# One block for the last layer unit, the second cross-attention and the router, and a reordered prologue in the first cross-attention

### What is the reference?

```python
def _L1_xattn_ref(query, keys, values, mask, Wq, bq, Wk, bk, Wv, bv, Wo, bo):
    q = _split_head(query @ Wq.T + bq)
    k = _split_head(keys @ Wk.T + bk)
    v = _split_head(values @ Wv.T + bv)
    weights = jnp.einsum('bhqd,bhkd->bhqk', q, k) * scale
    weights = jnp.where(mask == 0, jnp.float32(-1000000000.0), weights)
    weights = jax.nn.softmax(weights, axis=-2)        # over the queries
    wv = jnp.einsum('bhqk,bhkd->bhqd', weights, v)
    return wv.transpose(0, 2, 1, 3).reshape(B, -1, DIM) @ Wo.T + bo

def _L1_ffn_ref(x, w_gate, w_expert, b_expert):
    probs = jax.nn.softmax(hs @ w_gate, axis=1)
    best = jnp.argmax(probs, axis=1)
    mask = jax.nn.one_hot(best, E, dtype=jnp.int32)
    gate = jnp.sum(probs * mask.astype(probs.dtype), axis=1)
    locations = jnp.cumsum(mask, axis=0) - 1
    mask = mask * (locations < C).astype(jnp.int32)   # C = 100 tokens for one expert
    # out = gate * mask * (hs @ w_expert + b_expert)
```

### What does the change do?

The last unit's second part, the second cross-attention and the router become one block; `stage_cross1` and `stage_router` are replaced by `cross1` and `router`, whose pieces the engines of `stage_layers` call. Their tiles lie in the layers' product buffers (Q, T). Norms are taken by halves: the first half's stream is added before the last unit's filter; the second half's add, norm and query projection stand inside the attention loop; the router's first half is normalised at the loop's end. Keys and values are projected around the Hartley products of the last unit, output biases are added half by half, the table of exponentials is set after the GELUs, and the last stream copy stands behind the first exponentials. The router picks the expert from the logits, takes 1 / sum of exponentials as the gate, and does its exponential behind the choice; it has one filler instead of three. In the first cross-attention queries are projected before the second half's values, the first scores stand in front of those, and the filler is gone.

The diff, cut ("..." marks what is left out; the old stages are in the listing above):

```diff
-CROSS0_FILLERS, MOE_FILLERS, ROUTER_FILLERS = 1, 3, 3
+CROSS0_FILLERS, MOE_FILLERS, ROUTER_FILLERS = 1, 3, 1
...
+def statistics_half(dve, S, N, src, h):
+    for i in range(HB):
+        m = dve.bn_stats(S.stats[:, h, i], src[:, HB * h + i])
+    m.then_inc(N.stats, 1)
+    dve.wait_ge(N.stats, h + 1)
+    for i in range(HB):
+        m = dve.bn_aggr(S.mv[:, h, i], S.stats[:, h, i])
+    m.then_inc(N.mv, 1)
+
+
+def normalise_half(dve, S, N, src, dst, h):
+    dve.wait_ge(N.mv, h + 1)
+    dve.wait_ge(N.rstd, h + 1)
+    for i in range(HB):
+        b = HB * h + i
+        m = dve.tensor_scalar(dst[:, b], src[:, b], S.mv[:, h, i, 0:1], S.rstd[:, h, i:i + 1], ALU.subtract, ALU.mult)
+    m.then_inc(N.hat, 1)
...
+V_BANK = (1, 3)
...
                 act.wait_ge(S.in_x0, 16 * 10)
+                norm_scalar(act, S, N, 4, xT)
+                for h in range(2):
+                    act.wait_ge(qps, h + 1)
+                    act.activation(qT[:, h * HALF:(h + 1) * HALF], psum[:, 6 + h], ACT.Identity, bias=S.x0cols[:, 0:1]).then_inc(qTr, 1)
                 act.wait_ge(zero_v, NB // 2)
                 for h in range(2):
                     act.wait_ge(vps, h + 1)
...
-                        psum[:, 2 + h].rearrange("p (b r d) -> p b r d", r=XHC, d=XD), ACT.Copy).then_inc(vr, 1)
-                norm_scalar(act, S, N, 4, xT)
...
+                        psum[:, V_BANK[h]].rearrange("p (b r d) -> p b r d", r=XHC, d=XD), ACT.Copy).then_inc(vr, 1)
...
+                def v_half(h):
+                    bank = V_BANK[h]
+                    pe.matmul(psum[:, bank], S.ones[0:1, :], S.x0rows[0:1, 0, None, :].broadcast_to([1, HB, D]),
                               start=True, stop=False, skip_group_check=True)
                     for i in range(HB):
                         b = HB * h + i
-                        m = pe.matmul(psum[:, 2 + h, i * P:(i + 1) * P], S.ctxT[:, b * P:(b + 1) * P], S.x0w[:, 2],
+                        m = pe.matmul(psum[:, bank, i * P:(i + 1) * P], S.ctxT[:, b * P:(b + 1) * P], S.x0w[:, 2],
                                       start=False, stop=(i == HB - 1), skip_group_check=True)
                     m.then_inc(vps, 1)
-                keep_warm(pe, S, 7, CROSS0_FILLERS)
+
+                pe.wait_ge(S.in_x0, 16 * 10)
+                v_half(0)
                 norm_tensor(pe, S, N, 4)
                 for h in range(2):
                     pe.wait_ge(N.xT, h + 1)
                     pe.matmul(psum[:, 6 + h], S.x0w[:, 0], xT[:, h * HALF:(h + 1) * HALF], start=True, stop=True).then_inc(qps, 1)
...
+                    if n == 0:
+                        pe.wait_ge(vr if first else qTr, 2 if first else 1)
+                    if n == HB:
+                        pe.wait_ge(qTr, 2)
...
-                pe.wait_ge(vr, 2)
+                scores(0, 0, 0)
+                v_half(1)
+                scores(0, 0, XB)
                 pe.wait_ge(ones_v, 2)
-                pe.wait_ge(qTr, 2)
-                for k in range(0, XC, XB):
-                    scores(0, 0, k)
                 for n in range(NB + 1):
                     slot(n, n % 2)
...
+            for n in range(UNITS):
+                half_step(n, n - 1 if n else None, n + 1 if n + 1 < UNITS else None)
+
+        END = UNITS - 1
+        F = Flow()
+        F.xl, F.x2, F.q_out, F.absd = xl, x2, q_out, absd
+        F.early, F.late = (Q[:, h].rearrange("p a b n -> p (a b n)") for h in range(2))
+        F.work = T[:].rearrange("p a b n -> p (a b n)")
+        Y = cross1(nc, S, A, F)
+        G = router(nc, S, A, F)
...
+                rsqrt_half(pool, S, Y.N, 0)
+                rsqrt(END % 2, second_norm(END))
+                rsqrt_half(pool, S, Y.N, 1)
+                for h in range(2):
+                    rsqrt_half(pool, S, G.N, h)
...
-                dve.wait_ge(x2, UNITS)
-                for h in range(2):
-                    t = slice(HB * h, HB * h + HB)
-                    m = dve.tensor_tensor(xres[:, t], xres[:, t], xl[:, t], ALU.add)
-                m.then_inc(last, 1)
+                Y.add_stream(dve, 0)
+                Y.statistics(dve, 0)
+                Y.values(dve, 0)
+                filtered(END)
+                Y.normalise(dve, 0)
+                dve.wait_ge(p_in, END + 1)
+                statistics(END % 2, second_norm(END), in_psum(4))
+                Y.values(dve, 1)
+                Y.mask(dve)
+                dve.wait_ge(x1, END + 1)
+                normalise(END % 2, second_norm(END), in_sbuf(END % 2), hat2)
+                Y.add_bias(dve, 0)
+                Y.vector(dve, G)
+                G.vector(dve)
...
+                Y.take_keys(act)
+                Y.turned(act, 0, 2)
+                keep(END, second_norm(END), 4, p_in, x1)
+                Y.take_queries(act, 0, 3)
+                take_norm(END, second_norm(END), LW2, LB2)
+                switch(ACT.Gelu)
+                gelu(END)
+                switch(ACT.Exp)
+                Y.scalar(act, G, lambda: keep(END, None, 7, y_in, x2))
+                G.scalar(act)
...
+                Y.project_keys(pe)
+                Y.project_values(pe, 0, 3)
+                hartley(END, 1, 4)
+                Y.project_values(pe, 1, 1)
+                out(END)
+                Y.turn(pe, 0, 2)
+                bias(END, 1, 7)
+                Y.project_queries(pe, 0, 3)
+                turn(END, hat2)
+                pe.wait_ge(x1, END + 1)
+                stream(END, 7)
+                fc(END)
+                Y.first_scores(pe)
+                mproj(END, 0, 3)
+                Y.scores(pe, 1)
+                mproj(END, 3, LFB)
+                Y.tensor(pe, G)
+                G.tensor(pe)
...
+    keep, limit, kT, qT, vall = (piece(F.early, i * W, W) for i in range(5))
+    keep, limit, vall = (t.rearrange("p (b n) -> p b n", b=NB) for t in (keep, limit, vall))
+    wt, e = (piece(F.late, i * W, W).rearrange("p (j h n) -> p j h n", j=2, h=YH) for i in range(2))
+    vn, oT = (piece(F.late, 2 * W + i * 2 * D, 2 * D).rearrange("p (j d) -> p j d", j=2) for i in range(2))
+    mx, nmx, ssum, rs = (piece(F.late, 3 * W + i * 2 * YH, 2 * YH).rearrange("p (j h) -> p j h", j=2) for i in range(4))
...
+        def add_stream(dve, h):
+            dve.wait_ge(F.x2, LAST_U + h)
+            dve.tensor_tensor(xres[:, half(h)], xres[:, half(h)], F.xl[:, half(h)], ALU.add).then_inc(xa, 1)
+            dve.wait_ge(xa, h + 1)
...
+        def add_bias(dve, h):
+            dve.tensor_tensor(xres[:, half(h)], xres[:, half(h)], rows[:, 1, None, :].broadcast_to([P, HB, D]), ALU.add
+                              ).then_inc(xb, 1)
+
+        @staticmethod
+        def values(dve, h):
+            dve.wait_ge(vps, h + 1)
+            dve.tensor_tensor(vall[:, half(h)], psum[:, (3, 1)[h]].rearrange("p (b d) -> p b d", b=HB),
+                              rows[:, 0, None, :].broadcast_to([P, HB, D]), ALU.add).then_inc(vr, 1)
+
...
+            def residual(n):
+                x = xres[:, one(n), :].rearrange("p o d -> p (o d)")
+                dve.wait_ge(y_in, n + 1)
+                dve.tensor_tensor(x, psum[:, 5, 0:D], x, ALU.add).then_inc(y_out, 1)
+
+            dve.wait_ge(fl, 1)
+            dve.wait_ge(vr, 2)
+            weigh(0, 0)
+            for n in range(1, NB + 2):
+                if n < NB:
+                    weigh(n, n % 2)
+                if n == 2:
+                    Y.normalise(dve, 1)
+                if n <= NB:
+                    scale_values(n - 1, (n - 1) % 2)
+                if n == 1:
+                    Y.add_stream(dve, 1)
+                    Y.statistics(dve, 1)
+                if n == 2:
+                    Y.add_bias(dve, 1)
+                    dve.wait_ge(xb, 2)
+                if n == NB:
+                    G.normalise(dve, 0)
+                if n >= 2:
+                    residual(n - 2)
+                if n == NB - 1:
+                    dve.wait_ge(y_out, HB)
+                    G.statistics(dve, 0)
+            dve.wait_ge(y_out, NB)
+
...
+        @staticmethod
+        def project_keys(pe):
+            pe.wait_ge(in_y, 16 * 9)
+            pe.wait_ge(F.absd, LAST_U * 3 + 3)
+            pe.wait_ge(F.q_out, LAST_U * NQ + NQ)
+            for h in range(2):
+                pe.matmul(psum[:, 1 + h], w[:, 1], S.ctxT[:, h * HALF:(h + 1) * HALF], start=True, stop=True).then_inc(kps, 1)
+
+        @staticmethod
+        def project_values(pe, h, bank):
+            if h:
+                pe.wait_ge(kTr, 1)
+            for i in range(HB):
+                b = HB * h + i
+                m = pe.matmul(psum[:, bank, i * P:(i + 1) * P], S.ctxT[:, b * P:(b + 1) * P], w[:, 2], start=True, stop=True)
+            m.then_inc(vps, 1)
+
+        @staticmethod
+        def turn(pe, h, bank):
+            pe.wait_ge(kTr, 2)
+            turn_half(pe, S, Y.N, h, bank)
+
+        @staticmethod
+        def project_queries(pe, h, bank):
+            pe.wait_ge(Y.N.xT, h + 1)
+            pe.wait_ge(vr, 1)
```

(294 more changed lines are left out.)

244 lines of the change are left out of this document (28 added, 216 removed).

### What did one profiled run look like?

The page is one execution under the profiler, slowest core; times in us unless marked ns, Lnnn a source line. Parts: engine busy times, 40 slices in busy tenths (PEclk is TensorE's granted clock), DMA queues, the critical chain, the costliest instruction groups (busy, mean ns, idle before and its releaser), DMA issues. The chain is left out here.

```text
span 656.1 us, 9084 instructions
## 1 busy us (share of the span) xinstructions
PE 568.4 (87%) x3201; PEld 333.0 (51%) x3201; DVE 459.9 (70%) x1004; ACT 330.9 (50%) x564; POOL 82.7 (13%) x96
## 2 busy tenths in 40 slices
PE   4997799999777996899996569999999999988675
PEld 3443467776544564366665224554545545445434
DVE  2667355786646774545445699999999999973864
ACT  2343345455257773422221375676786777834640
POOL 2001221210142310100000100111101111001010
PEclk9999799999969999999999599999999999998758
DMA  9100000000030000411001400000000000000000
GB/s 317 22 0 1 0 1 2 1 1 1 1 97 1 2 1 4 160 33 32 16 16 38 153 0 1 0 1 0 0 1 0 1 0 1 0 0 1 1 0 33
DMA packets 11000, 15.49 MB, mean 24 GB/s; under 512 B 2768, under 2 KB 7760, under 8 KB 10704
## 3 DMA queue, kind: packets, MB, share of 16 engines
q1 hardware_dynamic: 10960, 14.97, 7.4%
HBM read 14.44 MB, written 0.52 MB: 23 GB/s over the span
## 5 line engine op out<-in xcount | busy, mean ns | idle before, releaser
L1621 PE MATMUL psum<-l_xnT,l_wqkv 128*128 128x512 f32 x96 | 51.6, 635 | 8.9 <-issue 7.0
L1432 DVE TENSOR_TENSOR l_r<-l_r,l_t 128x1024 f32<-128x1024 f32 x48 | 57.2, 1219 | 0.1
L1432 DVE TENSOR_TENSOR l_t<-l_q 128x1024 f32<-128x1024 f32 (+1 forms) x32 | 55.4, 1751 | 0.0
L1339 POOL TENSOR_TENSOR rstd<-rstd,nhalf 128x4 f32<-128x4 f32 x16 | 24.5, 1533 | 202.3 <-DVE rstd L1376 202.3
L1104 ACT ACTIVATE m_sg<-psum 128x512 f32<-128x512 f32 x32 | 19.0, 597 | 56.8 <-PE psum L1202 56.8
L1510 ACT ACTIVATE l_q<-psum,l_cols 128x512 f32<-128x512 f32 x48 | 32.7, 682 | 26.9 <-PE psum L1621 26.8
L1138 DVE TENSOR_TENSOR m_fT<-m_sg,psum 128x512 f32<-128x512 f32 x32 | 21.9, 688 | 31.0 <-ACT m_sg L1104 30.9
L1201 PE MATMUL psum<-xT,m_wg 128*128 128x512 f32 x64 | 33.1, 598 | 1.5 <-DVE m_fT L1138 1.5
L1210 PEld LDWEIGHTS psum<-m_wd,m_fT 128*128 128x128 f32 x256 | 30.8, 192 | 6.7 <-issue 6.7
L1202 PE MATMUL psum<-xT,m_wu 128*128 128x512 f32 x64 | 32.7, 592 | 0.0
L1621 PEld LDWEIGHTS psum<-l_xnT,l_wqkv 128*128 128x128 f32 x96 | 17.2, 198 | 30.0 <-issue 30.0
(11 more groups left out here) (265 smaller groups left out, 1253.5 us busy)
## 6 DMA issues: line engine op xcount, KB each, us to landing
l_wqkv<-in_lwqkv_dram SPq DMA_DIRECT2D x4, 384.0 KB, 5.5
m_wg<-in_mwg_dram SPq DMA_DIRECT2D x8, 128.0 KB, 2.3
m_wu<-in_mwu_dram SPq DMA_DIRECT2D x8, 128.0 KB, 2.4
m_wd<-in_mwd_dram SPq DMA_DIRECT2D x1, 1024.0 KB, 6.9
l_wf<-in_lwf_dram SPq DMA_DIRECT2D x4, 256.0 KB, 5.9
l_wm<-in_lwm_dram SPq DMA_DIRECT2D x1, 1024.0 KB, 8.4
xres<-in_x_dram SPq DMA_DIRECT2D x1, 512.0 KB, 3.7
p_wkT<-in_pwkT_dram SPq DMA_DIRECT2D x1, 512.0 KB, 4.1
```

Source lines behind the costliest of these rows:

```text
L1339: pool.tensor_tensor(S.rstd[:, h], S.rstd[:, h], S.nhalf[:, 0:HB], ALU.pow).then_inc(N.rstd, 1)
L1432: dve.tensor_tensor(out, x, y, op).then_inc(ham, 1)
L1621: pe.matmul(psum[:, Q_BANK[n]], wqkv[:, l, ORDER[n]], xnT[:, h], start=True, stop=True).then_inc(q_in, 1)
```

### How fast was the old version?

| what | value |
|---|---|
| median of 3 runs | 657.73 us (657.31 to 661.78) |
| profiled execution, its own time | 657.87 us |
| span of the profile | 656.1 us |
| granted TensorE clock, mean | 0.936 of full |
| busy: PE, PEld, DVE, ACT, POOL | 87%, 51%, 70%, 50%, 13% |

### What was expected?

The last 72 us were taken as bound by chains through VectorE, ScalarE and TensorE in turn, not one engine. Terms: 657.7 - 7 + 1 - 4 - 3 = 644.7 us; predicted 644.5 us, range 638 to 650.5.

### Did it help?

Change in run time: -1.1%.

| what | before | after |
|---|---|---|
| median | 657.52 us (4 runs, 657.25 to 661.78) | 651.55 us (4 runs, 650.19 to 652.34) |
| ratio to before, 95% interval | 1 | 0.9894 (0.9857 to 0.9931) |
| profiled execution | 657.87 us, span 656.1 us | 651.24 us, span 649.5 us |
| granted TensorE clock, mean | 0.936 | 0.927 |

A forecast was written before the change was run, and what follows sets the result against it.

The forecast's parts named there:

- other side: Last unit and loop: inserted VectorE work and half-clock TensorE only move the prologue, 660 us; within 1% 0.06, slower 0.02.
- a unit's end: Last unit of the layers: its end was estimated about 4 us later, near 604.
- Last unit and attention loop: Second cross-attention's prologue goes into the last unit's waits: 7 us gained, about 1 us given back.
- the norm at the loop's end: Router's first normalising, put into the end of the second cross-attention's loop: gives about 1 us back.
- the loop's fourth step: Second cross-attention's loop: this step was to start near 612 instead of 618.91, 7 us gained.
- The router: After the last residual: earlier normalising, no block end, seven fewer small VectorE steps; 4 us gained of 21.0.
- some: Router: part of the gain that a possibly slower TensorE clock eats; no separate size, 4 us taken.
- The first cross-attention's prologue: First cross-attention: with queries first, scores start near 191 instead of 198.27, second values' copy still ahead of exponentials; 3 us.

### Why the forecast had the direction and not the size

The measured gain is 6.0 us, from 657.52 to 651.55 us, and it comes from one place: the prologue of the second cross-attention was moved into the waits of the last layer unit, which is worth 5.0 us between the two traces. With the first cross-attention's prologue put back as it was, the kernel still took 651.05 us; with that prologue alone changed, 657.35, where the kernel before took 658.11 beside both (ratio of the latter 0.9989, 0.9960 to 1.0019). The 7 us that were forecast beyond this are missing mainly because TensorE ran at half clock in the router and fell to it in the expert stage, and because of a VectorE wait and a filler in the router. The forecast judged right that the change would be faster. Of its other side (inserted VectorE work and a half-speed TensorE that merely move the prologue, 660 us) parts came true, the half clock and a unit's end 3.1 us later (4 were estimated), but the first scores did not wait for that end.

**Last unit and attention loop: forecast 6 us (7 less 1 for the norm at the loop's end), measured 5.0** (5.7 in the trace with the first prologue put back). Right in mechanism and nearly in size. The first scores no longer waited for the unit's end, and the loop's fourth step started 8.8 us earlier, 1.6 of them already there at the layers' first and seventh unit: 7.2 us, as forecast with 7. Of these 2.2 were lost by the loop's end. The next step started only 7.8 us earlier (613.64 for 621.43 us), since its scores need the second half's queries; the one behind it was 8.2 us ahead again (615.78 for 623.95), so 0.6 us stayed lost. Timeline of the kernel after, ScalarE's copy of those queries, the scores and their masking:

```profile
612.33 0.69 ACT L2040 ACTIVATE l_q<-psum,y_cols 128x512 f32<-128x512 f32 x1 [1.56 <-PE psum L1974]
...
613.07 0.50 PE L1981 MATMUL psum<-l_q 32*128 32x128 f32 x8 [0.20 <-ACT l_q L2040]
...
613.64 0.69 DVE L1901 SCALAR_TENSOR_TENSOR l_q<-psum,l_q 128x512 f32<-128x512 f32 x1 [0.80 <-PE psum L1981]
```

The other 1.6 us went into the router's first statistics and normalising, which stand on VectorE between the sixth and the seventh residual; the forecast took 1 us for them. Timeline of the kernel after, sixth residual (L1920), normalising (L102), seventh residual:

```profile
622.74 0.29 DVE L1920 TENSOR_TENSOR xres<-psum,xres 128x128 f32<-128x128 f32 x1
...
625.69 1.12 DVE L102 TENSOR_SCALAR xhat<-xres,mv,rstd 128x128 f32<-128x128 f32 x4 [1.05 <-POOL rstd L110]
...
626.72 0.29 DVE L1920 TENSOR_TENSOR xres<-psum,xres 128x128 f32<-128x128 f32 x1
```

Before, the same two residuals lay 2.41 us apart instead of 3.98:

```profile
630.91 0.28 DVE L1798 TENSOR_TENSOR xres<-psum,xres 128x128 f32<-128x128 f32 x1
...
633.32 0.29 DVE L1798 TENSOR_TENSOR xres<-psum,xres 128x128 f32<-128x128 f32 x1 [0.51 <-PE psum L1852]
```

**The router: forecast 4 us, measured 0.** The step that failed is the price of a slower clock, which the forecast named as "some" and did not work out from rows; and it had no term for the wait of VectorE and the filler that are told below. The router's first half was normalised early and half of the small VectorE steps left the path, but it took 20.7 us behind the last residual, as before. The windows of the kernel after (start:end and length in us; busy us and count of TensorE's matmuls, of its weight loads, of VectorE, ScalarE and GpSimd; then the granted clock, the DMA share and GB/s) show why:

```profile
628.80:632.00 3.20, 3.18 (x15) 3.20 (x16) 1.25 (x8) 0.00 (x0) 1.20 (x2) 0.50 0.00 0
632.00:635.00 3.00, 2.83 (x8) 1.25 (x8) 1.72 (x5) 0.00 (x0) 0.00 (x0) 0.50 0.00 0
635.00:639.00 4.00, 3.31 (x16) 2.91 (x15) 0.74 (x4) 0.60 (x1) 0.00 (x0) 0.50 0.02 4
639.00:643.40 4.40, 4.24 (x21) 4.15 (x20) 1.90 (x8) 0.26 (x1) 0.00 (x0) 0.50 0.00 0
```

The clock is at half, 1.2 GHz, from the last residual to the end of the counts; before, it was at full speed from 641.00 on, behind three fillers of 128x512:

```profile
639.00:641.00 2.00, 2.00 (x4) 0.79 (x3) 1.68 (x7) 0.00 (x0) 1.20 (x2) 0.63 0.00 0
641.00:645.00 4.00, 3.22 (x26) 2.77 (x25) 0.55 (x3) 1.19 (x2) 0.00 (x0) 1.00 0.02 4
645.00:648.00 3.00, 1.85 (x17) 1.66 (x16) 2.23 (x11) 0.26 (x1) 0.00 (x0) 1.00 0.01 3
```

The chain of waits of the kernel after runs through what the slow engine did (start us, us, what):

```profile
628.82 1.84 PE psum L2181 x8
630.66 1.92 PE psum L2175 x8
...
632.68 0.06 DVE l_t L2129
...
633.28 1.12 DVE xhat L102 x4
...
636.25 1.87 PE psum L2181 x8
638.12 1.91 PE psum L2175 x8
640.03 0.32 PE psum L2196 x2
640.35 2.91 PE psum L2198 x14
```

Half the batches' logits (L2181) take 1.87 us, where all of them took 1.92 before; the longer part of the count (L2198, in the timeline 3.10 us) took 1.68. Timeline of the kernel before, all logits and that part of the count:

```profile
643.04 1.92 PE L1994 MATMUL psum<-r_wg,xT 128*128 128x8 f32 x16 [0.78 <-ACT xT L122]
...
648.27 1.68 PE L2005 MATMUL psum<-r_r,ones 128*128 128x56 f32 x14
```

And a part is order: VectorE waits at L2129 for the first half's experts, which end at half speed, and only then normalises the second half (L102 at 633.28, though GpSimd's part was done at 631.50). With that line behind the normalising and the one filler out, the router took 19.05 us and the kernel 649.74. With that line moved and three fillers ahead of the second half's transposes, the clock was at full speed when the logits began, the longer part of the count took 1.68 us, the router 16.9 us, and the kernel 647.29 us. So 3.8 of the 4 us were there: 1.65 us belong to the order and the filler together, the other 2.2 to the clock. The Trainium skill, "TensorE: Matmul & The Clock Gate", section "What's actually happening", names two states of the engine, 1.2 and 2.4 GHz. The trace agrees: the same eight records of logits took 1.87 us at a granted clock of 0.50 and 0.96 us at 1.00.

**The first cross-attention's prologue: forecast 3 us, measured 4.1 in its stage and nothing in the time.** The mechanism was right: the first minimum of the scores started 5.8 us earlier than before by the stage's own norm (191.53 - 183.25 us, for 198.27 - 184.18), and the norm of the next stage 4.1 us earlier. What failed is the step from the stage to the end: a gain ahead of the expert stage was taken to last, and 2.9 us were given back in that stage, 0.5 more at the start of the layers. The windows of the kernel after and of the one with the old prologue put back, around the expert router's logits, tell how:

```profile
264.00:267.00 3.00, 3.00 (x10) 2.27 (x11) 0.87 (x4) 0.82 (x2) 0.00 (x0) 0.50 0.95 388
267.00:270.00 3.00, 3.00 (x5) 1.15 (x4) 1.61 (x8) 1.31 (x2) 0.00 (x0) 0.50 0.05 22
```

```profile
264.00:267.00 3.00, 1.85 (x11) 1.00 (x9) 1.21 (x5) 1.20 (x2) 0.23 (x1) 1.00 0.84 284
267.00:270.00 3.00, 3.00 (x19) 2.39 (x20) 0.66 (x3) 0.55 (x2) 0.00 (x0) 1.00 1.00 387
```

With the new prologue TensorE falls to half clock in the logits and the first products; with the old one the clock holds. All four profiles with the new prologue and the expert stage as it was have this loss: the stretch from this stage's norm to the layers' took 99.42 us in the kernel after and in two that differ from it in the router alone, and 97.75 with the new prologue alone on the kernel before. Both profiles with the old prologue have none (96.48). One filler in the 0.78 us in which TensorE waits ahead of the logits brought the stretch to 96.46 us and the kernel to 649.56 us (7.2 us under the kernel before beside it, 656.74, where the whole change gained 6.0), so the loss is the clock's. The 0.5 us go with the clock as well: in the 4 us from 20 us behind the layers' norm on, the granted clock was 0.62 to 0.68 in the four profiles that have this loss, the one with one filler among them, and 1.00 in the four that don't; no run changes it alone. What in the earlier prologue makes the clock fall some 70 us later, behind a loop with the same instructions, stays open; it was not tried.

Forecast and outcome by term: loop 6 and 5.0 us, router 4 and 0.0, prologue 3 and 0.7 (4.1 less 2.9 and 0.5); with the 0.9 us from the untouched first stage that is the 6.6 us between the two spans.

### What carries over to other kernels?

Independent projections and masks that a later stage needs belong into the waits of the stage ahead of it: here that was worth 5.0 us, and it is priced from the timeline by the first step that both kernels share. A stage that is reordered or cut in front of TensorE work is priced at the clock that TensorE will be granted there, from rows at that clock: a half of the logits at half clock cost as much as all of them at full clock. And a gain measured at a stage's end counts only when the marks of the later stages still show it; here one line of GpSimd's norms for each stage was enough to see where it went.

### What did the runs show of the hardware?

TensorE was busy from 628.82 to 634.27 us in the kernel after (3.18 of the first 3.20 us, 2.83 of the next 3.00) with four logits, four expert products and one filler (two records each), and the granted clock stayed at 0.50 to the end of the counts at 643.2. With three fillers of 128x512 first, 4.85 us of them, it was at 1.00 from 633.50 on. And in the expert stage the same sequence of matmuls was granted full clock behind one prologue and half clock behind the other, with a difference of 2.9 us in the stage.
